# A new order of the same units, and of their PSUM banks, in a fused transformer block

**Trace summary.** The page is one execution under the profiler, slowest core; times in us unless marked ns, Lnnn a source line. Parts: engine busy times, 40 slices in busy tenths (PEclk is TensorE's granted clock), DMA queues, the critical chain, the costliest instruction groups (busy, mean ns, idle before and its releaser), DMA issues.

```text
span 140.4 us, 4027 instructions; the slowest of 8 cores (136.7 to 140.4 us)
## 1 busy us (share of the span) xinstructions
PE 130.0 (93%) x1574; PEld 98.2 (70%) x1574; DVE 79.3 (56%) x257; ACT 80.3 (57%) x138; POOL 57.2 (41%) x115
## 2 busy tenths in 40 slices
PE   5989979999999999779779997999999999999992
PEld 5978845768776876556265545889978766499981
DVE  0681256907448849396873996795375366432221
ACT  4035020499899997768874888727957603224310
POOL 7530000400499789423993016315554321203330
PEclk9999999999999999977977999999999999999999
DMA  4999999999999800000000000000000000010002
GB/s 123 192 309 285 361 324 314 325 290 298 306 399 385 282 29 5 0 5 0 0 2 5 0 0 0 5 5 0 5 5 0 5 5 0 0 75 5 2 5 75
DMA packets 5602, 15.54 MB, mean 111 GB/s; under 512 B 624, under 2 KB 880, under 8 KB 5456
## 3 DMA queue, kind: packets, MB, share of 16 engines
q1 hardware_dynamic: 5584, 15.28, 34.2%
HBM read 14.76 MB, written 0.52 MB: 109 GB/s over the span
## 4 chain that ended last, share of the span: by engine, by line
PE 76%; DVE 11%; issue 4%; DMA 4%; POOL 1%; SPq 1%; DVEq 0%
PE ps L861 14%; PE ps L782 10%; PE ps L771 9%; PE ps L795 9%; PE ps L810 8%; PE ps L823 7%; PE ps L874 7%; PE ps L758 5%; DVE ps L565 4%; DMA xa<-in_xk 4%; PE ps L840 3%; PE ps L802 2%; DVE stats L663 1%; POOL probs L399 1%; DVE mx L565 1%
## 5 line engine op out<-in xcount | busy, mean ns | idle before, releaser
L565 DVE CUSTOM_DVE_ANT_0 ps<-ps,future 128x256 f32<-128x256 f32 (+1 forms) x64 | 33.7, 589 | 14.3 <-PE ps L795 14.3
L466 ACT ACTIVATE probs<-ps 128x384 f32<-128x384 f32 (+1 forms) x32 | 20.9, 702 | 14.2 <-PE ps L810 14.1
L399 POOL TENSOR_SCALAR_AFFINE_SELECT probs<-probs 128x128 f32<-128x128 f32 (+1 forms) x48 | 15.2, 338 | 27.8 <-ACT probs L466 27.8
L771 PE MATMUL ps<-xT,wk_sb 128*128 128x256 f32 x64 | 19.1, 412 | 0.0
L782 PE MATMUL ps<-wv_sb,xT 128*128 128x256 f32 x64 | 18.0, 393 | 0.0
L810 PEld LDWEIGHTS ps<-q_sb,k_sb 32*128 32x128 f32 x384 | 12.8, 190 | 7.2 <-issue 5.6
L795 PE MATMUL ps<-k_sb,q_sb 32*128 32x256 f32 (+1 forms) x128 | 15.6, 555 | 2.2 <-DVE mx L565 0.8
L810 PE MATMUL ps<-q_sb,k_sb 32*128 32x128 f32 (+1 forms) x384 | 14.7, 282 | 2.7 <-issue 1.0
L771 PEld LDWEIGHTS ps<-xT,wk_sb 128*128 128x128 f32 x64 | 11.6, 198 | 4.4 <-issue 2.8
L425 POOL TENSOR_TENSOR il<-inter,ih 128x256 f16<-128x256 f32 (+1 forms) x12 | 7.5, 629 | 15.2 <-ACT ih L510 15.2
L782 PEld LDWEIGHTS ps<-wv_sb,xT 128*128 128x128 f32 x64 | 11.2, 189 | 3.5 <-issue 1.8
(11 more groups left out here) (82 smaller groups left out, 248.7 us busy)
## 6 DMA issues: line engine op xcount, KB each, us to landing
wg_sb<-in_wg SPq DMA_DIRECT2D x4, 688.0 KB, 17.0
wu_sb<-in_wu SPq DMA_DIRECT2D x4, 688.0 KB, 24.5
wd_sb<-in_wd SPq DMA_DIRECT2D x5, 512.0 KB, 14.6
xa<-in_xk SPq DMA_DIRECT2D x4, 256.0 KB, 4.3
wv_sb<-in_wv SPq DMA_DIRECT2D x1, 1024.0 KB, 10.1
wo_sb<-in_wo SPq DMA_DIRECT2D x1, 1024.0 KB, 25.9
wk_sb<-in_wk SPq DMA_DIRECT2D x1, 768.0 KB, 11.9
wq_sb<-in_wq SPq DMA_DIRECT2D x1, 768.0 KB, 13.5
```

The lines of the kernel that those rows point to most:

```text
L399: pool.affine_select(out=part, in_=part, compare_op=ALU.is_ge, fill=0.0, base=SHARE - 1, pattern=[[0, part.shape[1]], [SHARE, DIAG]], chan ...
L466: act.activation(probs[qt][t % PROBS[qt]][:, 2 * n:2 * n + 2, 0:SCOLS[qt]], ps[:, bank:bank + 2, 0:SCOLS[qt]], ACT.Exp, scale=HD ** -0.5). ...
L565: dve.tensor_tensor_reduce(out=part, in0=part, in1=future[:, lo:L], scale=1.0, scalar=NEG, op0=ALU.add, op1=ALU.max, accum_out=mx[e][:, qt ...
L771: i = mm(unit_bank(("kK"[half], n))[:, 0:LQ], qk_weight(wk0_sb, wk_sb, n, c), xT[:, c, LQ * half:LQ * half + LQ], start=(c == 0), stop=(c ...
```

**Starting point.**

| | before |
|---|---|
| time, median of 3 runs | 140.71 us (140.49 to 141.75) |
| span of the profiled execution, slowest core | 140.4 us (cores: 136.7 to 140.4) |
| TensorE busy | 130.0 us (93%) |
| VectorE, ScalarE, GpSimd busy | 79.3, 80.3, 57.2 us |
| mean granted clock of the cores | 0.974 to 1.000 |

**Task.**

```python
b, l, d = x.shape                       # 4, 512, 512; h, hd = 32, 16
n = layernorm(x)
q = (n @ Wq.T + bq).reshape(b, l, h, hd).transpose(0, 2, 1, 3)    # k and v likewise
scores = jnp.einsum('bhqd,bhkd->bhqk', q, k) / math.sqrt(hd)
scores = jnp.where(causal, scores, -jnp.inf)
att = jax.nn.softmax(scores, axis=-1)
out = jnp.einsum('bhqk,bhkd->bhqd', att, v)
x = x + out.transpose(0, 2, 1, 3).reshape(b, l, d) @ Wo.T + bo

def bitlinear(x, w):                    # w_gate, w_up: 1376 x 512, w_down: 512 x 1376
    scale = jnp.mean(jnp.abs(w))
    return x @ (jnp.round(jnp.clip(w / (scale + 1e-5), -1, 1)) * scale).T
n = layernorm(x)
x = x + bitlinear(bitlinear(n, w_gate) * bitlinear(n, w_up), w_down)
```

**Patch.** The four order strings are replaced by others with the same letters in another order, and the string of banks by one in which each unit takes, in the new order, the bank (for max and score units the banks) that comes free first. No unit is added or dropped, and the sizes of the units, the loads, the stores and the code that runs a unit stay as they are. In the new order of TensorE the projections of the later keys and values (`K`, `V`) lie among the attention units of both tiles up to the third and fourth `M`, and the last units of the three down projections (`n`, `N`, `U`) alternate; on VectorE the three outputs (`Y`) come last, one after the other.

```diff
--- before.py
+++ after.py
@@ -99,25 +99,20 @@
             "wo": [(kind, qt, c) for c in range(NC)],
         }.get(kind, [(kind, qt, t) for t in range(QUADS)])
 PE_ORDER = (
-    "KKVVVKVmvKvmvrvvMvvfkvkrkskkqkMkKkKqkqkfkwkRRqqvqvqmKvKvvqrmvVsvVrVfVwvVqVqmqVqmrsVVVVrfVmfsfmsrowrs"
-    "foMfsKKRMKKKsKKMKoRoFRFMSFySMRgFgFSSFgRMFgRSFOSSSnOOgOgnnnnnnynnnngggNgggNNNNNNNUUNNNUUUUUUUUU"
-)
+    'KKKKmvvmVvvqMvqvrqvqrkvMkqkkVkkqfVVkwmqkvvvRmKKrKvfsqqVsmKVqqVVfqrkwVfVrkVmssVkfrkvvvRfVvmsVmKKwrKsf'
+    'KrKMVKKVfKMssoFRoRMooFSFMRFySMSgRFMSFgRgRFSSFgSSnOOOOgnnnnnygnnggggNNNNggUUNNUNnnNUNUNUnUUNUUU')
 DVE_ORDER = (
-    "qVmmrvMvrMwRRqmvqrmjjrjjVwvmqrmVrVmjjjjmrwrjjjjMRMjjjjMRuRzMJyJMJiJRiJJJJRiMRiJJJJJJJJiuizyYiiiiiiYY"
-)
+    'qmmvMrrvqMwmVRmrvqmjjrVwjqjrmjjVrjRjvmmrjjwrMjVjMjjjRjRMuzRMJJyJMRiMRJiiJJRJJJJJJJJJJiuziyiiiiiiiYYY')
 ACT_ORDER = (
-    "kKxxaekaakaxxakataKtatxxtaaaetxxaxxaxxaetxxttxxettKttKttXXXXEXyXgXXigXXiEXXgiXXgiEXXEgigiygigigigigg"
-    "ii"
-)
+    'kKaaakaxxaktaxxetaKaxxxxtaeaxxkaxxaaaexxKttxxKeXXttXXEXXXytXEtgiXXXtXggtXXiEXXiEggtiyiggigiiggtigigi'
+    'it')
 POOL_ORDER = (
-    "hxxxxGGGGGGGGhbxxGGGGGGGdxxGxxxdxTxxTTTTxxTdduXXXXXXXDXiXXiXXDiXXiXXDDiuiiiiiii"
-)
+    'GxGGxGhxxGhxGxGxGxdxxbGdxxGGTGxxxxTdGGXXduXGTXXGXXXXXXDXiTXXDiXXDDiuTiiTiiiiiii')
 PE_BANKS = (
-    "0 1 2 3 4567 0 2345 6 7 1234 0156 2 3 0 1 5 3467 0 2 3467 1 3 4 6 7 1345 2 1 3457 6 1 3 0145 7 "
-    "3 6 0127 0145 2 7 6 2 0145 2367 0145 2 0167 2345 0 1 6 7 2 3 0145 0237 0145 2 3 0 1457 2 0 1345 "
-    "7 0123 4 0156 2347 0 1256 3 0 1247 5 6 0123 4 0156 7 2 0134 5 6 0127 3456 0 1 3 0145 2 7 6 3 0 "
-    "1 4 5 7 6 3 1 2 4 5 0 "
-)
+    '0 1 2 0345 6 0127 3 0 1245 7 6 1 2 1456 7 0 1245 6 1245 6 1 2345 0 1 2345 1 6 2 1 3457 0134 5 7 0 1 '
+    '2345 0 2346 5 0 2345 6 0 1 2345 6 1237 0 1245 3 7 1 0 1245 0 7 1245 0123 0145 6 2 3 0167 4 5 0124 '
+    '0156 7 0123 4567 0 0123 4 5 0167 5 4 2 0156 2347 0 1256 3 4 7 1 2345 6 7 0123 4 5 0 1 2 0 2 3 0 2 3 '
+    '0 2 4 3 0 ')
 
 
 def attention(order, **own):
```

**Estimate beforehand.** TensorE was taken to bound the kernel, busy 130.0 of 140.4 us though not full at 55 to 75 us. The sum was 140.7 - 2.0 (idle) - 1.5 (clock) + 0.4 (store) = 137.6 us, range 135.2 to 140.8.

**Effect.** The edit saved 3.2% of the run time.

| | before | after |
|---|---|---|
| time, median | 141.23 us (140.49 to 143.31, 4 runs) | 135.82 us (135.71 to 136.11, 4 runs) |
| ratio, 95% interval | | 0.9684 (0.9633 to 0.9734) |
| span of the profiled execution, slowest core | 140.4 us | 133.9 us (cores: 133.0 to 133.9) |
| TensorE busy | 130.0 us (93%) | 126.1 us (94%) |
| mean granted clock of the cores | 0.974 to 1.000 | 0.996 to 1.000 |

A forecast was written before the change was run, and what follows sets the result against it.

The forecast's parts named there:

- That idle time between 55 and 75 us would be filled: On TensorE, projections placed between the first tile's last attention units fill some 2.0 us of the 3.5 us idle there.
- it spreads the same K and V units more evenly: On TensorE, a dozen K and V units, about 0.43 us each, lie between the first tile's last attention units.
- The wait that the prediction named: Between 55 and 75 us, TensorE waits for VectorE's maxima, four of 0.59 us for each unit of the second query tile.
- The clock, 1.5 us: Shorter TensorE gaps make the low clock come more seldom, gaining 1.5 us of the 3.7 us between cores 4 and 5.
- The later store of the first query tile's output: At the very end, its 0.26 MB, an estimated 0.8 us, meets the last two stores; 0.4 us charged.
- The closing run of down projections: At the kernel's end on TensorE, this run was to keep its length of 4.61 us.
- The way to the other side: Four second-tile max units wait about 1 us more each, clock stays low, later store: 142.6 us; slower by over 1%: 0.18.

**Why the prediction was right in its range, and what it missed.**

The prediction said 137.6 us (135.2 to 140.8): 2.0 us of idle time filled, 1.5 us from the clock, 0.4 us lost to a later store. Measured were 135.82 us, 3.2% less than before: within the range, near its lower end, and 1.8 us below the forecast, as the idle time that was filled came out larger.

*The main cause.* In the old order TensorE had no projection from 58 to 72 us (core 4), in the midst of the first query tile's attention, and idled there, with waits of 0.4 to 1.0 us, most of them for a PSUM bank; on some cores the clock fell behind them (a mean below 0.99 in 49 of 232 core spans). In the new order projections and attention units are spread through each other up to 69 us, and with the new bank string a unit hardly waits for a bank. Order and string both have a part. With banks that were free by the trace, given out in the same manner to either order, the old order took 141.68 us and the new one 138.66, 3.0 us less; the change's own bank string takes the new order on to 135.82, 2.8 us less again. With banks by age the new order took 143.71, slower than the old kernel, and in the old order a new bank string changed nothing (ratio 1.004, 0.9999 to 1.0081). These are single strings, two for the old order and three for the new one, so the shares are no exact split.

*That idle time between 55 and 75 us would be filled: right, and 2.7 us instead of 2.0.* On a core at full clock TensorE was busy there for 16.61 of 20 us before and for 19.27 after. That the projections fill was shown by leaving out 4.7 us of them in the new kernel: at full clock that was worth 0.7 us (132.8, three core spans, against 133.5), and in time the kernel was longer, 139.73 us. Their place points the same way: with the projections alone moved ahead of the attention in the new order the kernel took 143.25 us, against 138.66 with banks fitted in the same manner, and TensorE was busy for 7.25 of 10 us from 65 to 75. There the waits were for banks, so the string may have a part in it.

*The step that failed: "it spreads the same K and V units more evenly", taken for enough.* The sum had no term for the banks, though the change replaced them all, and in the trace before, the four waits of TensorE between 58 and 69 us, 0.4 to 0.7 us each, were for banks that some other unit held. The wait that the prediction named, for the 0.59 us maxima of the second query tile, was none of them: two were for banks behind maxima of the first tile, one for a value block's and one for a pair of sums'. Filling that gap in the old order with eight K quarters, and banks given out anew, made the kernel 4.6% slower (146.98 us): TensorE idled for 6.45 of 20 us at 70 to 90 us, 4.0 us of it in waits for banks. Also missed was the 0.8 us at 10 to 25 us, where in the old order a max unit waited 0.8 us for the bank of one that VectorE was not done with. With 2.7, 0.8 and 0.2 us at the three places the full-clock gain is about 3.8 us (137.3 to 133.5), not 2.0.

*The clock, 1.5 us: right in size.* The slowest core lay 1.8 us above the full-clock median before and 0.4 us after: 1.4 us. The cause given for it, the idle time, holds in the main: with the 4.7 us of projections left out of the new kernel, TensorE idled 2.07 us between 55 and 60 us and then ran at a clock of 0.50 for 10 us, and 53 of 56 core spans had a mean clock below 0.99, against none of 32 with them. But idle time did not lower the clock each time: in the old kernel core 4 idled for 3.5 us in 55 to 75 us and had stretches at 0.67 and 0.69, and core 5 idled there for 3.4 us at a clock of 1.00. The Trainium skill, page "TensorE: Matmul & The Clock Gate", section "A second HAM failure mode: psum-queue depth-cycling", tells of a kernel whose TensorE idles briefly between groups of matmuls while it cycles through PSUM banks, so that its clock swings between two levels and throughput suffers. The trace of core 4 agrees, with single waits of 0.4 to 1.0 us in the old kernel, most of them for banks, ahead of the lower clock; that of core 5, with like waits at 1.00, does not.

*The later store of the first query tile's output, 0.4 us lost: too much.* From the last matmul to the end it was 2.6 us before (133.15 + 4.61 to 140.4) and is 2.7 us now:

```profile
125.93 5.25 PE ps L869 x42
```

(Start, length; then 131.18 to 133.9 us.) The closing run of down projections did not keep its length of 4.61 us: it is longer by 0.64 us, as some of the first tile's, twice as wide, now lie in it.

*The way to the other side*, four max units of the second tile that wait 1 us longer each once the projections are gone, did not come: TensorE's three waits ahead of max units come to 0.8 us in all.

Busy shares told nothing here: TensorE was busy for 93% before and 94% after, for a change of 3.2%. The Trainium skill, page "Perfetto Trace Analysis", section "Identifying the Most-Contended Engine", calls matmul busy time no good measure of the distance from the roofline; the trace agrees, since matmuls at half clock count as busy (4.96 of 5 us at a clock of 0.50, with the bank string alone).

**What to carry to other kernels.**

Where engines run fixed orders and share PSUM banks, order and banks are one decision: the same new order took 135.82, 138.66 or 143.71 us with three bank strings, against some 141 before, so an order is to be judged with banks fitted to it. Independent matmuls are worth much between units that wait for other engines or for banks; look at where they run out, and be ready for a gap that is filled from later work to open there again. To see whether busy work is the bound, leave some of it out: here 4.7 us of matmuls were worth about 1 us at full clock, and in the new kernel their absence cost 3 to 4 us.

**What the runs showed of the hardware.**

Less work made the kernel slower through the clock: with 4.7 us of projections left out of the new kernel, core spans at full clock were 132.8 us, but with cores at 0.950 up to 137.5 us in the profiled execution. And the sum of the waits does not decide it: in the new order with banks that were fitted anew (138.66 us) TensorE idled for 3.4 us between 50 and 90 us, in single waits of up to 1.14 us, at a granted clock of 1.00 throughout; in the old kernel core 4 idled for 3.5 us within 55 to 75 us and had stretches at 0.67 and 0.69, and core 5 idled for 3.4 us in the same 20 us and stayed at 1.00. How the waits must lie for the clock to fall is left open.
